# Q, K and V of four batches at a time, made transposed; their bf16 terms go through DRAM

**Profiler page.** One profiled execution on the slowest core, in us unless ns is written; L12 is line 12 of the kernel. 1 busy time (PEld: TensorE's weight loads), 2 busy tenths in 40 slices (PEclk: granted clock), 3 DMA queues, 4 the chain that ended last, 5 costly groups with the idle time before them and its releaser, 6 DMA issues. The chain is left out here.

```text
span 809.0 us, 17194 instructions
## 1 busy us (share of the span) xinstructions
PE 709.5 (88%) x5631; PEld 633.6 (78%) x5631; DVE 603.2 (75%) x1216; ACT 532.6 (66%) x1062; POOL 481.5 (60%) x857
## 2 busy tenths in 40 slices
PE   3799999999859999999999436999997999999696
PEld 3799999999846667776765235998887999899695
DVE  3688778878658888888886584887775878687484
ACT  4777777777456767776775114777685778686482
POOL 3365665665544555555553256677766776676763
PEclk9799999999969999999999656999998999999899
DMA  8555555554000111111111065676665677676420
GB/s 251 165 179 175 167 169 174 180 160 154 1 1 30 41 47 41 46 41 42 41 43 47 26 215 171 215 249 207 197 210 192 186 244 228 221 231 208 133 73 2
DMA packets 62504, 109.24 MB, mean 135 GB/s; under 512 B 9521, under 2 KB 44592, under 8 KB 62416
## 3 DMA queue, kind: packets, MB, share of 16 engines
q1 hardware_dynamic: 54624, 94.55, 36.8%
q0 software_dynamic: 6976, 13.30, 5.2%
q10 hardware_dynamic: 816, 0.30, 0.1%
HBM read 98.92 MB, written 14.42 MB: 140 GB/s over the span
## 5 line engine op out<-in xcount | busy, mean ns | idle before, releaser
L128 DVE TENSOR_TENSOR w_lo<-w_in,w_hi 128x512 fp32r<-128x512 f32 x138 | 118.7, 862 | 0.0
L1137 ACT ACTIVATE hidden<-wide,b_cols 128x256 f32<-128x256 f32 x184 | 77.0, 469 | 51.9 <-PE wide L134 51.9
L132 PE MATMUL bank<-w_hi,hidden_hi 128*128 128x256 f32 x368 | 107.9, 293 | 0.0
L132 PE MATMUL wide<-slotT_hi,w_hi 128*128 128x256 f32 x368 | 104.5, 284 | 1.4 <-DVE slotT_lo L128 1.4
L133 PE MATMUL bank<-w_lo,hidden_hi 128*128 128x256 f32 x368 | 105.7, 287 | 0.0
L134 PE MATMUL bank<-w_hi,hidden_lo 128*128 128x256 f32 x368 | 105.5, 287 | 0.0
L133 PE MATMUL wide<-slotT_lo,w_hi 128*128 128x256 f32 x368 | 104.4, 284 | 0.0
L134 PE MATMUL wide<-slotT_hi,w_lo 128*128 128x256 f32 x368 | 104.2, 283 | 0.0
L377 ACT ACTIVATE dots_hi<-wide,inv_norm 128x384 fp32r<-128x384 f32 x96 | 55.9, 582 | 51.6 <-PE wide L134 49.9
L1040 POOL DMA_INDIRECT out<-finished,scatter_ids x46 | 55.7, 1211 | 50.5 <-POOL scatter_ids L1037 34.4
L1017 POOL DMA_INDIRECT normed<-normed_rows,gather_ids x46 | 63.3, 1377 | 35.5 <-POOL gather_ids L1028 35.5
(11 more groups left out here) (201 smaller groups left out, 2155.3 us busy)
## 6 DMA issues: line engine op xcount, KB each, us to landing
w_in<-in_L_ffn_W SPq DMA_DIRECT2D x46, 1024.0 KB, 5.6
xT_in<-in_xT SPq DMA_DIRECT2D x32, 512.0 KB, 3.6
xin<-in_x SPq DMA_DIRECT2D x32, 512.0 KB, 3.5
residual_rows<-row SPq DMA_DIRECT2D x32, 128.0 KB, 1.7
normed_rows<-row SPq DMA_DIRECT2D x32, 128.0 KB, 1.7
b_rows<-in_L_ffn_b SPq DMA_DIRECT2D x23, 128.0 KB, 4.9
hb_all<-in_tok_wT SPq DMA_DIRECT2D x4, 256.0 KB, 6.6
qT<-max_T SPq DMA_DIRECT2D x64, 4.0 KB, 1.7
```

The source lines that it names most:

```text
L128: return nc.vector.tensor_tensor(dst, src, hi_part.bitcast(fp32), ALU.subtract)
L132: nc.tensor.matmul(acc, a_hi, b_hi, start=first, stop=False)
L1137: last = nc.scalar.activation(hidden[:, c, :], wide[:, p, (c % 2) * SLOT_TOKENS:(c % 2 + 1) * SLOT_TOKENS], ACT.Silu, bias=b1_cols[k][:, c ...
```

**Starting point.**

| what | value |
|---|---|
| median of three runs | 810.59 us (805.86 to 814.69) |
| the profiled execution's own time, its span | 810.71 us, 809.0 us |
| PE (TensorE matmul) busy | 709.5 us, 88% |
| DVE (VectorE) busy | 603.2 us, 75% |
| ACT (ScalarE) busy | 532.6 us, 66% |
| POOL (GpSimd) busy | 481.5 us, 60% |
| bytes moved by DMA | 109.24 MB |
| from 320 to 450 us: PE, DVE, ACT, POOL busy | 123.9, 105.9, 87.6, 70.9 of 130 us |

**Task.**

```python
base, others = x[:, 0], x[:, 1:]
dots = einsum('bsf,bntf->bnst', base, others)
sim = dots / norm(base)[:, None, :, None] / norm(others)[:, :, None, :]
feats = concat([base, einsum('bnst,bntf->bnsf', sim, others)])
h = feats @ W.T + b
n = layernorm(h)
Q, K, V = n @ Wq + bq, n @ Wk + bk, n @ Wv + bv   # 16 heads of Q share one K and one V
h = h + softmax(Q @ K.T / 4) @ V @ Wo + bo
h = h + gate * expert(layernorm(h))               # the best of 8 experts per token
```

**Change tried.** The tokens stage collects the transposed, normed tokens of four batches (512 columns) and multiplies with the weights as the stationary side: three tiles of 128 output rows (K and V in the first, padded; Q in two). ScalarE, VectorE and GpSimd split each tile into three bf16 terms, which are stored to DRAM; V is transposed back by TensorE, four small transposes for each four batches. The attention stage loads the terms from DRAM, stacked six times along the partitions, for four batches at a time, and has no transposes of Q and K and no copies of them. Its PSUM tiles are laid out anew, its steps are in another order with one step less of lag, and the rows of maxima are sent by one transfer from ScalarE's queue, where two from SyncE's queue sent them.

```diff
-        qkv_all = sbf("qkv_all", [P, B, QKV])
+        v_all = sbf("v_all", [P, B, 32])
+        terms = [sb1(f"terms{k}", [P, 3, GW], bf16) for k in range(TILES)]
...
+                def store_terms(g, n):
+                    i = TILES * g + n
+                    sp.wait_ge(low_done, i + 1)
+                    if n == 0:
+                        sp.dma_start(k_terms[g].rearrange("a d t -> d a t"), terms[n][K_ROWS, :, :]).then_inc(terms_stored[n], 16)
+                    else:
+                        sp.dma_start(q_terms[g, :, n - 1].rearrange("a p t -> p a t"), terms[n][:, :, :]).then_inc(terms_stored[n], 16)
...
+                def qkv_tile(g, n):
...
                     for c in range(KC):
-                        last = split_products(qkv_ps[:, 0:QKV], xnT_hi[k][:, c, :], xnT_lo[k][:, c, :],
-                                              qkv_w_hi[:, c, :], qkv_w_lo[:, c, :], c == 0, c == KC - 1)
+                        cols = slice(n * P, (n + 1) * P)
+                        last = split_products(qkv_ps[n % 2][:, 0:GW], qkv_w_hi[:, c, cols], qkv_w_lo[:, c, cols],
+                                              xnT_hi[k][:, c, :], xnT_lo[k][:, c, :], c == 0, c == KC - 1)
...
-                for t in range(B + 2):
+                for t in range(B + GROUP + 1):
...
+                    if at := tile_at(t):
+                        if at[1] < TILES:
+                            qkv_tile(*at)
+                        else:
+                            v_transposes(at[0])
...
+                    nc.scalar.activation(terms[n][:, 0, :], qkv_ps[n % 2][:, 0:GW], ACT.Identity,
+                                         bias=qkv_bias[:, n:n + 1]).then_inc(high_done, 1)
...
+                    nc.vector.scalar_tensor_tensor(out=rest[i % 2][:, :], in0=qkv_ps[n % 2][:, 0:GW], scalar=qkv_bias[:, n:n + 1],
+                                                   in1=terms[n][:, 0, :], op0=ALU.add, op1=ALU.subtract).then_inc(rest_done, 1)
+                    nc.vector.tensor_copy(terms[n][:, 1, :], rest[i % 2][:, :]).then_inc(mid_done, 1)
...
+                    gp.tensor_tensor(terms[n][:, 2, :], rest[i % 2][:, :], terms[n][:, 1, :],
+                                     ALU.subtract).then_inc(low_done, 1)
...
+                def load_group(g):
+                    k = g % 2
+                    wait(sp, sT_ready[1], GROUP * (g - 1))
+                    for n in range(TERMS):
+                        rows = slice(n * DK, (n + 1) * DK)
+                        sp.dma_start(kT[k][rows, :], k_terms[g, K_TERM[n]]).then_inc(group_loaded[k], 16)
+                        sp.dma_start(qT[k][rows, :, :].rearrange("d (m h) t -> d m (h t)", m=TILES - 1),
+                                     q_terms[g, Q_TERM[n]].rearrange("m (d h) t -> d m (h t)", d=DK)).then_inc(group_loaded[k], 16)
+                load_group(0)
+                load_group(1)
+                for t in range(B + LAG2):
+                    if (t + 3) % GROUP == 0 and 2 <= (t + 3) // GROUP < GROUPS2:
+                        load_group((t + 3) // GROUP)
...
-                def q_transposes(half, b, k):
-                    wait(pe, q_ready, b + 1)
-                    wait(pe, qT_copied[half], b)
-                    for n in range(HH):
-                        last = nc.tensor.transpose(q_ps[half][0:SROWS, n, :],
-                                                   q_parts[k][:, half * HH + n, :, :].rearrange("p t d -> p (t d)"), identb[:, :])
-                    last.then_inc(qT_ready, 1)
...
+                for t in range(B + LAG2 + 1):
+                    if 0 <= t - 3 < B:
+                        values_back(t - 3)
+                    if 0 <= t - 2 < B:
+                        scores_T(0, t - 2)
+                        scores_T(1, t - 2)
+                    if 0 <= t - 3 < B:
+                        context_transposes(t - 3)
+                    if 0 <= t - 1 < B:
+                        max_transpose(t - 1)
+                    if t < B:
+                        scores(0, t)
+                    if 0 <= t - 3 < B:
+                        output_product(t - 3)
+                    if 0 <= t - 4 < B:
+                        xn2_transposes(t - 4)
+                    if t < B:
+                        scores(1, t)
+                    if 0 <= t - 2 < B:
+                        values(t - 2)
+                    if 0 <= t - 4 < B:
+                        gate(t - 4)
...
+                    act.dma_start(qT[g % 2][SROWS:SROWS + MPARTS, :, j * P:(j + 1) * P], max_T[k][:, :]).then_inc(max_rows[k], 16)
...
-                        wait(dve, qT_ready, 2 * b + 1)
-                        wait(dve, sT_ready[0], b - 3)
-                        nc.vector.tensor_copy(qT[(u - 1) % 4][0:SROWS, 0:HH, :], q_ps[0][0:SROWS, :, :]).then_inc(qT_copied[0], 1)
...
+                for t in range(B + LAG2 + 1):
+                    if 0 <= t - 3 < B:
+                        normalise(t - 3)
+                    if t < B:
+                        head_max(0, t)
+                    if 0 <= t - 3 < B:
+                        residual2(t - 3)
+                    if t < B:
+                        head_max(1, t)
+                        split_max(t)
+                    if 0 <= t - 4 < B:
+                        gate_bias_add(t - 4)
```

More of the change, by code:

```diff
@@ L47, in tower @@
     E = tok_wT.shape[3]
-    DK = Wk.shape[1]
-    HEADS = Wq.shape[1] // DK
+    DK = 16
+    HEADS = E // DK
+    TILES = E // P + 1
     NE, _, HID = W1.shape
@@ L53, in tower @@
     NO = NV - 1
-    QKV = E + 2 * DK
+    V_ROWS, K_ROWS = slice(0, DK), slice(32, 32 + DK)
+    GROUP = 4
+    GROUPS2 = B // GROUP
+    GW = GROUP * P
     EPS = 1e-5
@@ L140, in tower @@
         const_done, wo_bias_in = sem("const_done"), sem("wo_bias_in")
+        CONSTS = 5
         part1 = ExitStack()
@@ L160, in tower @@
         xn = [sb1(f"xn{k}", [P, E]) for k in range(2)]
-        xnT_hi = [sb1(f"xnT_hi{k}", [P, KC, P], fp32r) for k in range(2)]
-        xnT_lo = [sb1(f"xnT_lo{k}", [P, KC, P], fp32r) for k in range(2)]
+        xnT_hi = [sb1(f"xnT_hi{k}", [P, KC, GW], fp32r) for k in range(2)]
+        xnT_lo = [sb1(f"xnT_lo{k}", [P, KC, GW], fp32r) for k in range(2)]
+        qkv_w_hi, qkv_w_lo = sb1("qkv_w_hi", [P, KC, TILES * P], fp32r), sb1("qkv_w_lo", [P, KC, TILES * P], fp32r)
+        rest = [sb1(f"rest{k}", [P, GW]) for k in range(2)]
+        terms = [sb1(f"terms{k}", [P, 3, GW], bf16) for k in range(TILES)]
+        vT = sb1("vT", [DK, GW])
+        qkv_w = hb_all[:, B - NV * KC - TILES:B - NV * KC, :].rearrange("p a e -> p (a e)").rearrange("p (c n) -> p c n", c=KC)
         w_in = hb_all[:, B - NV * KC:B, :].rearrange("p (n c) e -> p n c e", n=NV)
@@ L175, in tower, with tile_at @@
         xnT_ready, xnT_hi_done, xnT_lo_done = sem("xnT_ready"), sem("xnT_hi_done"), sem("xnT_lo_done")
-        qkv_ready, qkv_stored = sem("qkv_ready"), sem("qkv_stored")
-        xnT_ps, qkv_ps = bank[0], bank[1]
+        qkv_ready, high_done, rest_done, mid_done, low_done = (
+            sem("qkv_ready"), sem("high_done"), sem("rest_done"), sem("mid_done"), sem("low_done"))
+        terms_stored = [sem(f"terms_stored{k}") for k in range(TILES)]
+        vT_done, v_back, v_done = sem("vT_done"), sem("v_back"), sem("v_done")
+        xnT_ps, qkv_ps = bank[0], [bank[1], wide[:, 3, :]]
+        def tile_at(t):
+            g, n = divmod(t - GROUP - 1, GROUP)
+            return (g, n) if 0 <= g < GROUPS2 and t >= GROUP + 1 else None
         base_ps, mix_ps = bank[2], bank[3]
@@ L200, in _ @@
                 sp.dma_start(b1_in[:, :], b1.rearrange("e (c p) -> (e c) p", p=P)).then_inc(b1_loaded, 16)
-                for b in range(2, B + 2):
+                def store_terms(g, n):
[5 more added lines that the diff above has]
+                        sp.dma_start(q_terms[g, :, n - 1].rearrange("a p t -> p a t"), terms[n][:, :, :]).then_inc(terms_stored[n], 16)
+                for b in range(2, B + GROUP + 5):
                     if b < B:
@@ L204, in _ @@
                         load_xT(b)
+                    if (at := tile_at(b - 3)) and at[1] < TILES:
+                        store_terms(*at)
+                for n in range(TILES):
+                    sp.wait_ge(terms_stored[n], 16 * GROUPS2)
             @block.gpsimd
@@ L261, in _ @@
                         inverse_norms(b + 2)
+                    if (at := tile_at(b)) and at[1] < TILES:
+                        terms_low(*at)
+                for b in range(B, B + GROUP):
+                    if (at := tile_at(b)) and at[1] < TILES:
+                        terms_low(*at)
             @block.tensor
@@ L332, in _ @@
             def _(act):
-                for dst, src in ((qkv_w[:, :, 0:E], Wq), (qkv_w[:, :, E:E + DK], Wk), (qkv_w[:, :, E + DK:], Wv)):
-                    act.dma_start(dst, src.rearrange("(c p) n -> p c n", p=P)).then_inc(qkv_w_in, 16)
+                act.dma_start(qkv_w, qkv_in).then_inc(qkv_w_in, 16)
                 nc.scalar.preload_act_table(ACT.Square)
```

(227 more changed lines are left out.)

339 lines of the change are left out of this document (64 added, 275 removed).

**Outcome.** Run time went up by 16.9%.

The changed kernel takes 947.52 us (median of four runs, 940.86 to 949.89) against 809.45 us before: a ratio of 1.169, 95% interval 1.160 to 1.178. It is 17% slower. The profiled execution took 940.86 us, with a span of 938.9.

What follows compares the result with a forecast made beforehand. It took TensorE and VectorE together to bound attention. Plus 18 us (tokens 6, its end 8, first load 4) against minus 17 in attention meant no change: 811 us, 8 times in 10 between 793 and 831.

Steps and rivals of the forecast that it cites:

- The tokens stage was to grow by 6 us: Tokens stage: 9,216 columns for 6,912 on TensorE add up to 9 us; 6 taken, because fewer weight loads come with it.
- The end of the tokens stage and the first load: Between tokens and attention: two further tiles, splitting and store alone, 8 us; loading 1.5 MB before attention starts, plus 4.
- the 8 to 9 of the sum: Start of attention: loading 1.5 MB of stacked terms takes 8 to 9 us, replacing about 5 us of splitting.
- A step of attention was to take 6.0 us instead of 6.58: Attention: removed transposes and copies make each batch 0.55 us shorter, minus 17 us over 32 batches.
- a chain through VectorE's normalising and the maxima: Attention: normalising, context transposes, `scores` and first maximum form a chain with about 1 us of gap on VectorE.
- TensorE's 1 us and VectorE's 1.5 us of removed work: Attention, per batch: Q and K transposes cost TensorE about 1 us; three copies cost VectorE about 1.5 of 6.5 us.
- The strongest way to slower: Attention: group loads crowd the small transfers of maxima, `scores_T` waits, 6.4 us per batch, kernel 825 us.

**Why the prediction was wrong.**

It said 811 us, no change; measured were 947.5, a ratio of 1.169. The main cause is three new waits, none of them work. The largest is that stores hold up loads of `x` in one queue: with the stores moved two steps later, and nothing else, 947.5 became 888.6 us. The second is that loads onto 16 neighbouring partitions are slow, 8.3 us for 256 KB, and hold up small transfers: with the rows spread six apart, and nothing else, a load took 3.5 us and the kernel 899.6. The third is the issue of a transfer in the ring that sets attention's step: moved behind the second exponential, with the rows spread as well, it saved 20 us more. With all three undone the kernel took 829.1 us.

- **The tokens stage was to grow by 6 us.** It grew by 65. The step that failed is that only the work was summed (columns, weight loads, splitting), and not the order of SyncE's queue. The stores wait there for the third bf16 term, the last link of a chain over four engines, and the loads of `x` wait behind them. With the stores two steps later and everything else kept, the loop was 9.5 us longer than before and ScalarE's wait for `x` fell from 55.6 us to 1.3, so the missing term was 55 us. The sum of the work was near, but not all of the 9.5 us is work: from 60 to 200 us TensorE was then busy for 134.1 us, where it was 138.3 before. The clock differed too: between 60 and 200 us it was 0.88, with TensorE busy for 114.3 us and a product of 384 columns at 378 ns; with the stores moved it was 1.00, the product at 335 ns. How much of the 55 us this is, no run shows.

- **The end of the tokens stage and the first load were to cost 12 us, 8 and 4.** They cost 21.8. From the last products of the tokens loop to the opening of attention it took 18.6 us instead of 7.6, so 11.0 more, and from there to the first maximum 18.5 instead of 7.8, so 10.7 more: both terms were too small, the second by more. The step that failed there took the time of 1.5 MB from 1 MB landing in 5.6 us on 128 partitions. Each load of terms writes 16 neighbouring partitions, and the first group took 17.4 us at 125 GB/s, part of it moving the second group's bytes. With the rows six apart in the same packets, a load landed in 3.5 us instead of 8.3, the first group took 10.8 us and the two terms together cost 15.2. The second was then the 4 us forecast, but by luck: the load took about 2 us more than the 8 to 9 of the sum, and so did what it replaces (6.7 us, not 5).

- **A step of attention was to take 6.0 us instead of 6.58.** In steps in which TensorE waited for no transfer it took 6.78. The mechanism forecast was a chain through VectorE's normalising and the maxima; the chain that bound was another, through ScalarE's two exponentials, the values and their copy. ScalarE issues the transfer of the maxima within it, and the prediction had no term for the 0.62 us of that issue. With the issue behind the second exponential a step took 6.19 us. TensorE's 1 us and VectorE's 1.5 us of removed work were indeed gone, but the ring did not pass through them.

- **The strongest way to slower was named rightly and sized wrongly.** It was that group loads crowd the transfers of the maxima: 6.4 us a batch, 825 us in all. It happened: TensorE's matmuls waited 26.9 us for those rows, and attention grew by 46.8 us instead of shrinking by 17. With the rows six apart the wait was 2.2 us, and attention 35.6 us shorter. What the prediction did not see is that a slow destination makes the crowding large.

- **The transposes taken away were worth little.** With all three waits undone, attention is only 5.2 us shorter than before: 0.39 us per batch in the steady steps, given back in part at its start. From the first maximum of the first batch to that of the sixth it took 32.0 us, where it took 27.4 before; the granted clock is 0.50 there for 20 us behind 16.55 us of idleness. How much of it is the clock was not tried.

**What to carry to other kernels.**

A transfer that waits for the end of a long chain does not belong ahead of prefetching loads in the same queue (here it cost 55.4 us of the loop): put it later by as many steps as its buffer allows (two were enough here), and look in the trace for loads issued right behind a store. Size a load by the partitions that it writes as well as by its bytes (here 256 KB took 8.3 us or 3.5); if the order of rows is free, as along a contraction, try them spread (here 48 us less). When work is removed from a busy engine, follow the ring of waits of one step before counting it as gain, with the issue of each transfer as a term of the engine that issues it (here 0.62 us, and 0.59 of the step).

**What the runs showed of the hardware.**

- The same 256 KB in the same packets of 8 KB landed in 8.3 us (median of 48 loads) on 16 neighbouring partitions and in 3.5 us on 16 that lie six apart.
- In the changed kernel an issue held SyncE for 0.32 us for a store of 128 KB (`residual_rows`), 0.38 for a store of `q_terms`, 0.45 for a load of `x` and 0.42 for a load of `q_terms` (medians), this last for 0.59 us with the partitions six apart; ScalarE's queue it held for 0.62 us for the 8 KB of maxima. With loads that landed in 3.5 us, a pair of issues for 272 KB took 1.27 us, and 7.0 of the first group's 10.8 us passed until the last of its loads was issued.
- The issue on ScalarE's queue ran beside an exponential that had started (304.33 to 304.95 within 304.21 to 305.22); ahead of that exponential it cost the step 0.59 us.
